# A selective state-space block on one core: another order of work in the prologue, the opening step and the drain

**Profiler page.** How to read it: one execution, slowest core, us unless ns; L and a number is a source line. 1 busy time by engine, 2 the same in 40 slices (tenths; PEclk the granted TensorE clock), 3 DMA queues, 4 the chain that set the end, 5 groups by cost and what they waited for, 6 DMA issues and landing times.

```text
span 3570.3 us, 63707 instructions
## 1 busy us (share of the span) xinstructions
PE 3005.8 (84%) x19444; PEld 1928.0 (54%) x19444; DVE 3355.6 (94%) x2589; ACT 2918.7 (82%) x6446; POOL 3303.5 (93%) x1667
## 2 busy tenths in 40 slices
PE   7688888888888888888888888888888888888877
PEld 4345555555555555555555555555555555555544
DVE  0699999999999999999999999999999999999998
ACT  4788888888888888888888888888888888878765
POOL 0699999999999999999999999999999999999997
PEclk8789999989999999999899999999999999999988
DMA  8655556555556555555555655555655555655532
GB/s 248 171 159 174 175 164 178 173 165 170 178 165 176 171 168 171 177 164 175 172 168 171 178 162 176 172 166 172 179 159 177 175 162 174 182 157 167 152 123 71
DMA packets 277564, 601.38 MB, mean 168 GB/s; under 512 B 27025, under 2 KB 93841, under 8 KB 277234
## 3 DMA queue, kind: packets, MB, share of 16 engines
q1 hardware_dynamic: 277234, 597.27, 56.1%
HBM read 477.89 MB, written 119.28 MB: 167 GB/s over the span
## 4 chain that ended last, share of the span: by engine, by line
POOL 42%; issue 37%; DVE 12%; ACT 4%; PE 2%; DMA 1%; SPq 1%; POOLq 1%; DVEq 0%; ACTq 0%
POOL h L1181 27%; POOL dbu L1190 7%; DVE h L1049 4%; POOL dtx L1206 4%; POOL dbu_third L1199 4%; DVE ps_dbu L1039 2%; DVE h L1082 2%; DVE h L1070 2%; ACT dec L843 1%; POOLq L250 1%; DMA xsh<-xs_rows 1%; DVE h L1067 1%; ACT L924 0%; DVE yz L1095 0%; DMA xs_rows<-xs 0%
## 5 line engine op out<-in xcount | busy, mean ns | idle before, releaser
L1181 POOL TENSOR_TENSOR h<-h,c_bc 128x1024 f32<-128x1024 f32 x1022 | 2400.9, 2359 | 131.2 <-DVE h L1049 116.7
L843 ACT ACTIVATE dec<-rep,a_neg 128x256 f32<-128x256 f32 x2816 | 1193.9, 495 | 222.4 <-DVE h L1049 218.3
L1049 DVE TENSOR_TENSOR_SCAN h<-dec,ps_dbu 128x1024 f32<-128x1024 f32 x512 | 1169.5, 2284 | 41.6
L558 PE MATMUL ps_sum<-h,fold 128*32 128x256 f32 x8192 | 693.1, 412 | 497.1 <-POOL h L1181 492.2
L1039 DVE TENSOR_TENSOR ps_dbu<-rep,ps_b 128x1024 f32<-128x1024 f32 (+1 forms) x768 | 875.4, 1140 | 34.9 <-DMA rep<-dtx_rows 4.3
L872 ACT ACTIVATE ps_dbu<-rep,a_neg 128x256 f32<-128x256 f32 x1024 | 447.0, 468 | 270.5 <-DVE h L1070 238.2
L538 PE MATMUL ps_zo<-xz,w_in 128*128 128x256 f32 x2048 | 647.3, 471 | 0.7 <-issue 0.7
L558 PEld LDWEIGHTS ps_sum<-h,fold 128*32 128x32 f32 x8192 | 164.9, 110 | 887.4 <-POOL h L1181 764.2
L1190 POOL TENSOR_TENSOR dbu<-rep,b_bc 128x1024 f32<-128x1024 f32 x256 | 604.5, 2361 | 3.5 <-DMA b_bc<-bc_rows 3.5
L1082 DVE TENSOR_TENSOR_SCAN h<-ps_dbu,dbu 128x512 f32<-128x512 f32 x512 | 593.3, 1200 | 0.9 <-ACT ps_dbu L872 0.9
L538 PEld LDWEIGHTS ps_zo<-xz,w_in 128*128 128x128 f32 x2048 | 459.6, 236 | 188.2 <-issue 115.1
(11 more groups left out here) (130 smaller groups left out, 2639.0 us busy)
## 6 DMA issues: line engine op xcount, KB each, us to landing
rep<-dtx_rows SPq DMA_DIRECT2D x512, 512.0 KB, 4.6
dtx_rows<-dtx SPq DMA_DIRECT2D x512, 128.0 KB
xs_rows<-xs SPq DMA_DIRECT2D x128, 262.0 KB, 2.3
xsh<-xs_rows SPq DMA_DIRECT2D x128, 262.0 KB, 3.5
xsh<-xs_rows SPq DMA_DIRECT2D x128, 261.5 KB, 4.3
xsh<-xs_rows SPq DMA_DIRECT2D x128, 261.0 KB, 5.1
xsh<-xs_rows SPq DMA_DIRECT2D x128, 260.5 KB, 5.8
x_ln<-x SPq DMA_DIRECT2D x32, 512.0 KB, 6.1
```

Source lines behind the costliest of these rows:

```text
L558: last = nc.tensor.matmul(ps_y[j * CB:(j + 1) * CB, a * T:(a + 1) * T], fold[:, :], h[:, i % NH, j, :], start=False, stop=(n == QN - 1))
L843: last = nc.scalar.activation(dec[:, n, j, :], rep[:, k, 0, j, :], ACT.Exp, scale=a_neg[:, 2 * m + k, j, n:n + 1])
L1049: v.tensor_tensor_scan(h[:, n, :, :].rearrange("p c t -> p (c t)"), dec[:, n, :, :].rearrange("p c t -> p (c t)"), ps_dbu[:, :], 0.0, ALU. ...
L1181: nc.gpsimd.tensor_tensor(hb, hb, c_bc[:, par, n, :][:, None, :].to_broadcast([P, NB, T]), ALU.mult).then_inc(s_hc, 1)
```

**Old kernel.**

| what | value |
|---|---|
| median of 3 runs | 3571.34 us (3571.26 to 3573.47) |
| the profiled execution's own time | 3572.14 us |
| its span | 3570.3 us |
| VectorE busy | 3355.6 us, 94% |
| GpSimd busy | 3303.5 us, 93% |
| TensorE busy | 3005.8 us, 84% |
| ScalarE busy | 2918.7 us, 82% |
| chain that ended last | GpSimd 42%, issue 37%, VectorE 12%, ScalarE 4% |
| DMA | 601.38 MB, mean 168 GB/s |
| granted TensorE clock, mean | 0.922 of full speed |

**Task.**

```python
shift, scale, gate = split(silu(c) @ ada_w.T + ada_b)          # modulation
xn = layernorm(x) * (1 + scale) + shift
x_in, z = split(xn @ in_proj_w.T)
u = silu(causal_conv4(x_in) + conv_b)
dt_r, B, C = split(u @ x_proj_w.T)                             # 64, 16, 16
dt = softplus(dt_r @ dt_proj_w.T + dt_proj_b)
A = -exp(A_log)
h_t = h_{t-1} * exp(dt_t * A) + (dt_t * u_t) * B_t             # scan over 128 steps
y_t = sum_n h_t * C_t + u_t * D
out = x + gate * ((y * silu(z)) @ out_proj_w.T)
```

**Patch.** The nine small loads are issued after the second of the eight modulation weights and no longer after the last. In SyncE's prologue the dt stores of pair 1 move ahead of the shifted loads of the second group, and the first of those goes from ahead of the dt stores of pair 0 to near the end. The convolution and silu of pair 0 of the second group move from the prologue into the opening step, together with the other two; in that step ScalarE makes the decays of pair 1 (`decays(0, 0, 1, 0, 0)`) and the rest of pair 0's ahead of the silus. In the last step the four partial output projections stand at other places among the sums of states. Two thresholds of semaphores on TensorE follow the new order.

```diff
             for k in range(KC):
                 eng.dma_start(ada_w[k], ada_wt[k]).then_inc(s_ada[k], 16)
                 if k == 1:
                     load_x(0)
-            for dst, src in small:
-                eng.dma_start(dst, src).then_inc(s_small, 16)
+                    for dst, src in small:
+                        eng.dma_start(dst, src).then_inc(s_small, 16)
@@ SyncE, fill
                 store_c(0, 0)
-                load_shifted(1, 1, 0)
                 store_dtx(0, 0, 0, 1)
                 store_dtx(0, 0, 0, 0)
-                store_conv_input(1, 1, 1)
                 spread(0, 0, 0, 0, 0)
                 spread(0, 0, 0, 0, 1)
                 load_b(0, 0)
                 load_c(0, 0)
+                store_conv_input(1, 1, 1)
                 spread(0, 0, 0, 1, 0)
                 spread(0, 0, 0, 1, 1)
-                load_shifted(1, 1, 1)
-                store_conv_input(1, 1, 2)
                 store_dtx(0, 0, 1, 1)
                 store_dtx(0, 0, 1, 0)
+                load_shifted(1, 1, 0)
+                store_conv_input(1, 1, 2)
+                load_shifted(1, 1, 1)
@@ TensorE, convolve
-                need(pe, s_dt, min(M - 3, 2) if isinstance(M, int) and M < NP + 3 else all_of(M - 4, NP * G))
+                need(pe, s_dt, (0 if M < NP else 2) if isinstance(M, int) and M < NP + 3 else all_of(M - 4, NP * G))
@@ TensorE, dt_proj
-                need(pe, s_u, 2 * (M + 4) if isinstance(M, int) and M < 2 else all_of(2 * (M + 5), NC * G))
+                need(pe, s_u, NC if isinstance(M, int) and M < 2 else all_of(2 * (M + 5), NC * G))
@@ TensorE, step
                 if opens(g, m):
-                    convolve(1, 1, 1)
-                    convolve(1, 1, 2)
+                    for later_m in (0, 1, 2):
+                        convolve(1, 1, later_m)
...
                 if closes(g, m):
                     last_out_begun(0)
+                    last_out_begun(1)
                 item(g, par, m, 0, sum_states, 4)
                 if closes(g, m):
-                    last_out_begun(1)
+                    last_out_begun(2)
...
-                if closes(g, m):
-                    last_out_begun(2)
...
+                item(g, par, m, 0, sum_states, 7)
                 if closes(g, m):
                     last_out_begun(3)
-                item(g, par, m, 0, sum_states, 7)
@@ TensorE, fill
                 spread_b(0, 0, 1)
+                dt_proj(0, 0, 1)
                 whole_in(1, 1, 1)
-                convolve(1, 1, 0)
                 whole_in(1, 1, 2)
-                dt_proj(0, 0, 1)
@@ ScalarE, opening
                 decays(0, 0, 0, 1, 2)
+                conv_input(1, 1, 3)
+                decays(0, 0, 1, 0, 0)
+                third_decays(0, 0, 0)
+                last_decays(0, 0, 0, 1)
                 nc.scalar.preload_act_table_set("silu_and_others")
-                for m in (1, 2):
+                for m in (0, 1, 2):
                     silu_u(1, 1, m)
                 silu_z(0, 0, 0)
                 nc.scalar.preload_act_table_set("natural_log_exp_and_others")
-                conv_input(1, 1, 3)
                 softplus(0, 0, 2)
-                decays(0, 0, 1, 0, 0)
-                third_decays(0, 0, 0)
-                last_decays(0, 0, 0, 1)
@@ ScalarE, fill
                 softplus(0, 0, 0)
+                softplus(0, 0, 1)
                 conv_input(1, 1, 1)
-                nc.scalar.preload_act_table_set("silu_and_others")
-                silu_u(1, 1, 0)
-                nc.scalar.preload_act_table_set("natural_log_exp_and_others")
                 conv_input(1, 1, 2)
-                softplus(0, 0, 1)
```

**After the run.** New time over old: 1.0019, so close to no change.

The changed kernel takes 3578.31 us (median, 3576.68 to 3580.51) against 3572.15 us for the kernel before in the same runs: a ratio of 1.0019, 95% interval 1.0012 to 1.0026, some 6 us slower. The forecast was 3568.5 us, from 3560 to 3575.

A forecast was written before the change was run, and what follows sets the result against it. VectorE (94% busy) and GpSimd (93%) were taken to pace the repeated stages, unchanged, so shifts of start and end were summed: 3571.3 - 5.5 - 2.5 - 0.8 + 7 = 3569.5, stated as 3568.5 us, 8 times in 10 from 3560 to 3575.

The forecast's parts named there:

- the gain of the prologue: Time until VectorE and GpSimd run: 5.5 us less from early small loads, 2.5 us less from earlier dt stores.
- the cost of the opening: Opening step: third dt made at about 145 us instead of 138.19, 7 us more, with everything after hanging on it.
- The mechanism of the opening: Opening step: silus follow the decays, convolutions need the silu before, pair 1's spread comes late; third dt 7 us later.
- The reason given for the late spread: Opening: pair 1's spread queues behind a shifted load waiting for the first convolution, near 118.5; landing at 127 to 129.
- 5.5 us for the early small loads: Prologue: ScalarE's copy of product rows starts near 25 instead of 31.74, 6 to 7 us less; 5.5 kept.
- the prediction's rival: Small packets delay weights, prologue gives back only 2 us, opening costs 11: 3580 us; slower by over 0.2% given 0.1.
- 2.5 us for dt stores ahead of shifted loads: Prologue: dt stored ahead of 1 MB of shifted loads shortens the 6.08 us landing and spreads behind it: 2.5 us.
- 0.8 us in the drain: Last step: with the last partial product behind the last sum, gating (0.70 us) overlaps matmuls: 0.8 us less.
- The sum: Whole kernel: 3571.3 - 5.5 - 2.5 - 0.8 + 7 = 3569.5 us, stated as 3568.5.
- the best chance: Whole kernel: time within 0.2% (7.1 us) of the kernel before, chance 0.6; faster 0.3, slower 0.1.

**Why the prediction was wrong.**

The main cause of the measured slowdown is the opening step. From VectorE's first input term to the third dt it takes 45.70 us instead of 36.02. With the opening and the prologue's order around it put back, and the early small loads and the new drain kept, the kernel took 3568.4 us against 3578.3 for the whole change and 3572.9 for the kernel before beside it. The forecast of 3568.5 us missed by 9.8 us mainly because the gain of the prologue was put at 8.0 us and was 1.4, and the cost of the opening at 7 us and was 9.7. All distances below are from one execution of each kernel and can differ by about 1 us between executions.

- **The mechanism of the opening: right, its size too small.** The prediction said that the third dt would be late because the silus now stand behind the decays, each convolution waits for the silu before it, and pair 1's decays wait for a late spread. It put the cost at 7 us; it was 9.7. ScalarE's order alone, tried on the kernel before, lengthened the distance by 2.7 us and gave 3576.2 us. The spread came 4.1 us later against the first input term than in that run, and the third round of silu and convolution, moved in from the prologue, took 2.9 us.
- **The reason given for the late spread: about half of it at most.** The prediction blamed the shifted load that waits for the first convolution. It had the landing right (127 to 129 us; ScalarE could start on it at 128.3). But with the spread issued 6 us earlier, ahead of that load, it still landed near 127 us and the kernel took 3577.7 us, as good as unchanged. Against the first input term it came at most 2.2 us sooner; 1.9 of the 4.1 us stayed. The likely reason for those is traffic: the change moved a shifted load of 1 MB from 80 to 95 us, where the DMA engines fell from 52% to 14% busy, into the stretch from 95 to 130, where they were already 90% and 68% busy. No run tested that by itself.
- **5.5 us for the early small loads: the step that failed.** The prediction took the 6 to 7 us by which ScalarE could copy the product rows earlier, and kept 5.5 of them. The rows were copied 7.7 us earlier (6.0 to 7.7 us in the five kernels with the early small loads). The prediction even named the x load that still queues behind the output weights, and took off only about 1 us for it. It arrived no earlier than before: it landed at 43.7 us against 43.0, in both kernels just behind those weights, and its means were taken at 43.68 us instead of 43.97. TensorE waited for a copy that stands behind these means on ScalarE, then ran its next matmuls at a mean granted clock of 0.60 after standing idle (6.13 us for a group that takes 3.7), and of the lead 0.7 us was left at the next copy of the convolution input and 2.1 us at the first dt. With the x load issued ahead of the weights the first dt came 3.1 us earlier still, and the kernel took 3576.0 us. The Trainium skill, "DMA: Bandwidth & Descriptors", Queues, rings and completion order, says that each DMA engine consumes the descriptors of a ring in order; the x load agrees, landing 17.6 us after its issue with 2 MB of output weights ahead of it and 12.6 us after it without them. The small packets did delay the modulation weights, as the prediction's rival had it: the last products began at 23.0 to 24.6 us in the five kernels with the early small loads, against 21.9 and 22.0 in the two without. In the changed kernel that was hidden behind the wait for the x load.
- **2.5 us for dt stores ahead of shifted loads: wrong.** The stores landed in 6.09 us against 6.08. So the 1 MB ahead of them had not set that time. The distance from the first dt to the first input term even grew, from 16.82 to 17.52 us; that is not clearly from the new order, for with the order put back and the small loads early it was 17.29 us.
- **0.8 us in the drain: right.** The 0.84 us without matmuls around the gating are gone, hidden under the last partial product. From the first gated y of the last step to the end the two runs with the old drain took 41.9 and 42.4 us and the five with the new one 40.4 to 41.7, 1.0 us less on average.
- **The sum.** Terms of -5.5, -2.5, -0.8 and +7 gave a small gain. Measured: -1.4 for both prologue terms together, -1.05 for the drain and +9.7 for the opening, with -0.5 in the long middle, which is within the spread of the traces, hence +6.7. That the time stayed within 0.2% of the one before (+0.19%), as given the best chance, was luck: the sign was wrong, and the range ended 3 us too low. Nearest was the rival that the prediction named and thought unlikely, a prologue that gives back only 2 us and an opening that costs 11, 3580 us. The opening had been summed link by link and the prologue not: its gain was read at the first link that moved.

The next thing that the runs showed is where a wait goes. Putting the decays first did shorten the wait in front of the third scan, from 10.37 to 7.76 us. But a wait of 12.18 us appeared in front of the last scans, since the sums that free their buffer stand on TensorE behind the convolutions and the dt product. With only pair 1's decays moved behind the softplus the third dt came 7.9 us sooner and the kernel took 3573.3 us, level with the one before; 2.9 us of that were not seen at the end. VectorE's wait for the next step's last decays, 2.25 us instead of 0.64, is 1.6 us of them.

Not settled: how the 4.1 us of the late spread divide between traffic and the wait for the convolution (at most 2.2 us for the latter, from one trace). No run has the new opening with the shifted loads at their old places. The drain, too, was read from traces and not run alone.

**What to carry to other kernels.**

Follow an early gain in a prologue through every later join, and ask at each what else has to arrive; a lead that meets a transfer queued behind bulk weights is worth only what that transfer allows. Before work is moved behind a wait, list what is queued behind that work on each engine: here the silus released convolutions, those a dt product, and that the sums which free a state buffer. Look also at how busy the DMA engines are where a transfer is taken out and where it is put in: here it left a stretch in which they were half idle for one that was nearly full. What that alone costs is not shown here.

**What the runs showed of the hardware.**

A spread of 512 KB lands in a median of 4.5 us over the whole kernel. Issued at 113.67 us behind stores and two shifted loads, it took 13.5 us, in a stretch (110 to 130 us) in which the 16 DMA engines were busy all the time and moved 215 GB/s. From 32 to 40 us, in the weight loads, they were as busy and moved 394 GB/s. So the busy share of the DMA engines does not say how much they move. SyncE's issue instructions stretch as well: the one at 14.22 us in the prologue of the changed kernel, behind the weights, took 9.89 us, and the same one took 3.43 us in the kernel before, where most take 0.43. Why is not shown.
